# A graph kernel whose source-sorted edges are padded to one tile of 128 instead of two

**Profile.** How to read it: one execution, slowest core, us unless ns; L and a number is a source line. 1 busy time by engine, 2 the same in 40 slices (tenths; PEclk the granted TensorE clock), 3 DMA queues, 4 the chain that set the end, 5 groups by cost and what they waited for, 6 DMA issues and landing times. The chain is left out here.

```text
span 8746.4 us, 194271 instructions
## 1 busy us (share of the span) xinstructions
PE 4978.1 (57%) x44832; PEld 4141.3 (47%) x44833; DVE 5251.2 (60%) x18608; ACT 3827.2 (44%) x11245; POOL 6308.4 (72%) x6844
## 2 busy tenths in 40 slices
PE   0222222222388888888874544444444478878887
PEld 0111111111277777777763444444444366657776
DVE  6666666666677777777766222222222377778888
ACT  3000000000277777777772222222222255558887
POOL 0777777777377777777762777777777766659998
PEclk9999999999999999999996555555555598889999
DMA  4222222222143333333350222222222233328887
GB/s 154 56 56 56 56 56 56 56 56 56 57 157 79 79 78 79 78 79 78 79 70 25 80 79 79 79 79 79 79 79 79 80 71 71 72 65 209 207 207 196
DMA packets 904035, 762.88 MB, mean 87 GB/s; under 512 B 352948, under 2 KB 810867, under 8 KB 903988
## 3 DMA queue, kind: packets, MB, share of 16 engines
q1 hardware_dynamic: 692698, 392.17, 18.0%
q0 software_dynamic: 188224, 341.43, 13.5%
q10 hardware_dynamic: 23066, 28.74, 0.9%
HBM read 479.93 MB, written 281.95 MB: 87 GB/s over the span
## 5 line engine op out<-in xcount | busy, mean ns | idle before, releaser
L1022 POOL DMA_INDIRECT layer_bt<-table_b,layer_row x1708 | 1682.0, 985 | 650.7 <-issue 508.0
L1357 POOL DMA_INDIRECT rows_by_target<-send_msg,send_want x1708 | 1644.5, 963 | 668.9 <-issue 519.8
L592 POOL DMA_INDIRECT rows_by_source<-sort_edge,sort_row_i x1612 | 1567.1, 972 | 682.9 <-issue 481.2
L1421 PE MATMUL send_ps_x<-lut_x,send_hot_t 128*128 x5124 | 896.7, 365 | 1069.7 <-ACT send_msg L1382 1059.2
L1421 PEld LDWEIGHTS send_ps_x<-lut_x,send_hot_t 128*128 128x128 bf16 x5124 | 685.8, 139 | 1235.0 <-issue 1181.5
L1401 DVE COPY send_msg<-send_ps_x 128x384 f32<-128x384 f32 x427 | 238.1, 558 | 1586.8 <-DMA rows_by_target<-send_msg,send_want 1586.8
L1203 PE MATMUL layer_ps_ag<-lut,layer_hot_t 128*128 x5124 | 873.8, 277 | 374.5 <-DVE layer_pre L1113 369.9
L553 PE MATMUL sort_pre<-sort_hot,earlier_b 128*128 128x392 bf16 x403 | 204.1, 506 | 1539.4 <-DVE sort_hot L491 1539.4
L573 ACT ACTIVATE sort_edge<-sort_lo 128x12 f32 (+1 forms) x403 | 87.5, 217 | 1922.3 <-DMA sort_edge<-edge_attr 1876.8
L1786 POOL TENSOR_SCALAR target_hot<-iota,target_dest,target_weight 128x128 f32<-128x128 f32 x902 | 784.6, 876 | 103.6 <-DVE target_weight L1874 96.4
L553 PEld LDWEIGHTS sort_pre<-sort_hot,earlier_b 128*128 128x128 bf16 x403 | 42.1, 104 | 1624.4 <-DVE sort_hot L491 831.5
(11 more groups left out here) (237 smaller groups left out, 13397.5 us busy)
## 6 DMA issues: line engine op xcount, KB each, us to landing
target_msg<-rows_by_target SPq DMA_DIRECT2D x451, 256.0 KB, 3.8
weights_row<-rows_by_target SPq DMA_DIRECT2D x451, 136.0 KB, 2.6
layer_row<-rows_by_source SPq DMA_DIRECT2D x427, 140.0 KB
target_line<-sources_by_target SPq DMA_DIRECT2D x451, 128.0 KB, 3.4
sort_edge<-edge_attr SPq DMA_DIRECT2D x402, 140.0 KB, 2.4
layer_bt<-table_b,layer_row POOLq DMA_INDIRECT x1708
rows_by_target<-send_msg,send_want POOLq DMA_INDIRECT x1708, 2.4
rows_by_source<-sort_edge,sort_row_i POOLq DMA_INDIRECT x1612, 2.4
```

Source lines behind the costliest of these rows:

```text
L592: nc.gpsimd.indirect_dma_start(c.rows_s[:, :], bass.IndirectOffsetOnAxis(row_i[:, q, 0, j:j + 1], 0), edge[:, q, j, :], None).then_inc(edg ...
L1022: nc.gpsimd.indirect_dma_start(bt[:, q, j, :], None, c.tab_b[0:pl.n, :], bass.IndirectOffsetOnAxis(row_i[:, q, j, DST:DST + 1], 0)).then_i ...
L1357: nc.gpsimd.indirect_dma_start(c.rows_d[:, :], bass.IndirectOffsetOnAxis(want[:, q, j:j + 1], 0), msg[:, q, j, :], None).then_inc(sent[q], 16)
L1421: last = t_.matmul(ps_x[t][:, j, 0:W], hot_t[:, t, j * P:(j + 1) * P], c.lut_x[:, bass.ds(blocks[j // UNIT[0]] * (3 * W) + k * W, W)], sta ...
```

**Old kernel.**

| | us |
|---|---|
| median of 3 runs | 8734.85 |
| the profiled execution | 8748.28 |
| span of its records | 8746.4 |
| PE (TensorE) busy | 4978.1 |
| DVE (VectorE) busy | 5251.2 |
| ACT (ScalarE) busy | 3827.2 |
| POOL (GpSimd) busy | 6308.4 |

**Task.**

```python
# layer 0, per edge (src -> tgt), 65 edge features
ni, nj = x[src], x[tgt]
mask = edge_attr[:, 0:1] < 8
f = elu(concat([ni, nj, ni - nj, edge_attr[:, :65]]) @ Wf + bf) * mask
a = tanh((ni @ Wq) * (f @ Wk) * scale @ Wa)
s = exp(a) / exp(segment_sum(a, src))[src]
aggr = segment_sum(s * f, src)
out0 = (x + aggr) @ Wu + bu
# layer 1
ew = sigmoid(gelu(concat([x[row], x[col]]) @ w1 + b1) @ w2 + b2)
deg = segment_sum(ew with self loops, col); dinv = rsqrt(deg)
out1 = segment_sum((x @ conv_w)[row] * dinv[row] * ew * dinv[col], col) + conv_b
```

**Patch.** The unit of the source order becomes one tile, so there are 1659 units in 415 groups (1660 tiles). VectorE and TensorE load four block numbers a group where they loaded two, and VectorE adds four sums of 129 columns to the accumulator where it added two. Layer 0's sums of a group no longer alternate between two PSUM banks by group: tiles 0 and 1 go to one bank, 2 and 3 to the other, in every group, so TensorE waits for all adds of the group before. `sum_up` is moved behind `look_up` in TensorE's order. The pre-activation is added in place in PSUM; the products get an SBUF tile of their own. The block numbers lie in two tiles instead of one. The target order is not touched.

```diff
-UNIT = (2, 4)
+UNIT = (1, 4)
...
-        c.blk = sb("blk", [1, 2, pl.map], i32)
+        c.blk = [sb(f"blk{k}", [1, -(-n // P) * P], i32) for k, n in enumerate(pl.units)]
...
-                link(v.tensor_scalar(odd[:, :], last_run[:, 0, :], 1, None, ALU.bitwise_and))
-                link(v.tensor_scalar(last_run[:, 0, :], last_run[:, 0, :], 1, 8, ALU.logical_shift_right, ALU.logical_shift_left))
+                link(v.tensor_scalar(odd[:, :], last_run[:, 0, :], G // UNIT[0] - 1, None, ALU.bitwise_and))
+                link(v.tensor_scalar(last_run[:, 0, :], last_run[:, 0, :], 2, 9, ALU.logical_shift_right, ALU.logical_shift_left))
...
-        pre = s.sb("pre", [P, 2, G, d])
+        prod = s.sb("prod", [P, 2, G, d])
...
-                    a.activation(feat[:, t, :, :], pre[:, t, :, :], ACT.Exp, bias=c.minus_1[:, 0:1]).then_inc(ex_ready, 1)
+                    a.activation(feat[:, t, :, :], ps_ag[t][:, :, 0:d], ACT.Exp, bias=c.minus_1[:, 0:1]).then_inc(ex_ready, 1)
...
-                    v.tensor_tensor(dest, dest, ps_sum[at.slot(2)][:, j * ZW:(j + 1) * ZW], ALU.add).then_inc(added, 1)
+                    v.tensor_tensor(dest, dest, ps_sum[j // 2][:, j % 2 * ZW:(j % 2 + 1) * ZW], ALU.add).then_inc(added, 1)
...
-                    wait(dve, dot_ready, at.g(ahead + 1 - 2))
-                    v.tensor_tensor(pre[:, t, :, :], ps_ag[t][:, :, 0:d], bt[:, q, :, :], ALU.add).then_inc(pre_ready, 1)
+                    v.tensor_tensor(ps_ag[t][:, :, 0:d], ps_ag[t][:, :, 0:d], bt[:, q, :, :], ALU.add).then_inc(pre_ready, 1)
...
-                    v.scalar_tensor_tensor(feat[:, t, :, :], feat[:, t, :, :], 1.0, pre[:, t, :, :], ALU.min,
+                    v.scalar_tensor_tensor(feat[:, t, :, :], feat[:, t, :, :], 1.0, ps_ag[t][:, :, 0:d], ALU.min,
...
-                    v.scalar_tensor_tensor(pre[:, t, :, :], feat[:, t, :, :], 1.0, ps_ag[t][:, :, d:2 * d],
+
+                    wait(dve, dot_ready, at.g(ahead + 1 - 2))
+                    v.scalar_tensor_tensor(prod[:, t, :, :], feat[:, t, :, :], 1.0, ps_ag[t][:, :, d:2 * d],
...
-                    v.tensor_reduce(dot[:, t, :], pre[:, t, :, :], AX.X, ALU.add).then_inc(dot_ready, 1)
+                    v.tensor_reduce(dot[:, t, :], prod[:, t, :, :], AX.X, ALU.add).then_inc(dot_ready, 1)
...
-                    wait(pe, added, at.g(ahead + 1 - 2) * PER + 1 if at.groups is None or at.u + ahead >= 2 else 0)
+                    pe.wait_ge(added, at.g(ahead) * G + 1)
                     for j in range(G):
-                        b, k = j // UNIT[0], j % UNIT[0]
-                        last = t_.matmul(ps_sum[t][:, b * ZW:(b + 1) * ZW], hot[:, q, j, :], z[:, t, j, :],
-                                         start=(k == 0), stop=(k == UNIT[0] - 1))
+                        last = t_.matmul(ps_sum[j // 2][:, j % 2 * ZW:(j % 2 + 1) * ZW], hot[:, q, j, :], z[:, t, j, :],
+                                         start=True, stop=True)
                     last.then_inc(sums_ready, 1)
...
                     if at.has(5):
                         turn_attr(at, 5)
+                    if at.has(4):
+                        look_up(at, 4)
                     if at.has(1):
                         sum_up(at, 1)
-                    if at.has(4):
-                        look_up(at, 4)
                     if at.has(5):
                         turn_hot(at, 5)
```

More of the change, by code:

```diff
@@ L94, in gnn @@
         c.iota_b = sb("iota_b", [P, P], bf16)
-        c.minus_half = sb("minus_half", [P, P])
+        c.minus_half = sb("minus_half", [P, nb])
         c.part = sb("part", [P, 1])
@@ L246, in _ @@
                 v.tensor_scalar(c.part1[:, :], c.part_i[:, :], 1, None, ALU.add).then_inc(s_const, 1)
-                v.tensor_scalar(c.minus_half[:, :], c.iota_i[:, :], -1.0, -0.5, ALU.mult, ALU.add).then_inc(s_const, 1)
+                v.tensor_scalar(c.minus_half[:, :], c.iota_i[:, 0:nb], -1.0, -0.5, ALU.mult, ALU.add).then_inc(s_const, 1)
                 v.tensor_scalar(c.dump_s[:, :], c.part_i[:, :], pl.dump[0], None, ALU.add).then_inc(s_const, 1)
@@ L341, in _ @@
                 sp.wait_ge(s_blkw, 32)
-                sp.dma_start(c.blk[0:1, :, :], c.blk_dram.rearrange("(a k) r -> a k r", a=1)).then_inc(s_blkr, 16)
-                sp.wait_ge(s_blkr, 16)
+                for k in range(2):
+                    sp.dma_start(c.blk[k][0:1, :], c.blk_dram[k:k + 1, 0:c.blk[k].shape[1]]).then_inc(s_blkr, 16)
+                sp.wait_ge(s_blkr, 32)
             @block.vector
@@ L926, in load_blocks @@
     n = len(regs)
-    eng.load(regs, c.blk[0:1, key, bass.ds(at.g(ahead) * n, n)])
+    eng.load(regs, c.blk[key][0:1, bass.ds(at.g(ahead) * n, n)])
     return [eng.snap(r, min_val=0, max_val=c.nb - 1) for r in regs]
@@ L958, in layer0_edges @@
     PER = G // UNIT[0]
+    assert UNIT[0] == 1
     with Scope(nc, "layer0") as s:
@@ L1594, in add_degrees @@
                     first = at.i * UNROLL + (at.u // BATCH - 1) * BATCH
-                    dve.load(regs, c.blk[0:1, 1, bass.ds(first, BATCH)])
+                    dve.load(regs, c.blk[1][0:1, bass.ds(first, BATCH)])
                     blocks = [dve.snap(r, min_val=0, max_val=nb - 1) for r in regs]
@@ L1882, in body @@
                     if at.has(0) and at.u % UB == 0:
-                        dve.load(regs, c.blk[0:1, 1, bass.ds(at.g(), UB)])
+                        dve.load(regs, c.blk[1][0:1, bass.ds(at.g(), UB)])
                         for k, reg in enumerate(regs):
```

**After the run.** New time over old: 1.0687, so slower.

The kernel after takes 9336.55 us (median of 4 runs, 9317.53 to 9352.9) against 8735.82 us (4 runs): a ratio of 1.0687 with a 95% interval of 1.066 to 1.0714. It is slower by 6.9%, where 1.3% faster was forecast.

A forecast was written before the change was run, and what follows sets the result against it. GpSimd's issue of indirect DMAs was taken to bound layer 0 and the send pass. From 8735.82 us, 12 x (5.16 + 5.07) = 123 us goes, with some us allowed for a slipping pace: 8618 us, range 8598 to 8665.

The forecast's parts named there:

- 12 groups fewer in layer 0 and in the send pass: Both stages that walk the source order: 12 of 427 groups go at an unchanged pace, 12 x (5.16 + 5.07) = 123 us.
- The step that failed: TensorE in layer 0: sums behind the lookups leave its work the same; its 0.85 us wait a group for products absorbs it.
- VectorE's room: Layer 0: two more adds and block numbers take 0.8 to 1.0 of VectorE's 1.12 us wait, staying just inside 5.16 us.
- The forecast's way to slower: Layer 0: VectorE's or TensorE's turn passes GpSimd's, 5.6 us a group, about 8795 us; slower by over 0.2% had chance 0.05.
- Writing the pre-activation to PSUM changes no operation's size: Layer 0: adding the pre-activation in PSUM was taken to leave every operation's size unchanged.

**Why the prediction was wrong.**

The forecast was 8618 us, in a range of 8598 to 8665; the time was 9336.55 us. Its sum was 12 groups fewer in layer 0 and in the send pass, at GpSimd's pace. That held in the send pass; in layer 0 GpSimd no longer set the pace, because one step on what is added failed.

- **The step that failed: moving the sums behind the lookups on TensorE would leave its work the same and be absorbed by its wait of 0.85 us a group.** The work did stay the same, but the order closed a loop. VectorE's one-hots for group n+5 reuse the buffer of group n+1 (four buffers) and so wait for that group's sums. With the sums behind the lookups, which wait for this round's products, products, lookups, sums, one-hots and the next features, pre-activation and products follow each other one at a time. At the full clock that takes 6.34 us a group, against the 5.16 us in which GpSimd issues four gathers. **This is the main cause.** The order alone, put into the kernel before, took it from 8755.66 to 9617.51 us. Six one-hot buffers instead of four, with all the rest of the change kept, brought the kernel to 8617.13 us, beside 8755.66 us before the change on the same chip; the loop body of twelve groups that went with those buffers gave 9474.26 us when it stood with four. The wait was checked for length, and not for who would wait for the end of the work that was moved.
- **The clock, which the forecast left out, adds to it.** The loop leaves TensorE idle twice in a group, 1.06 us before the transposes and 0.89 us before the lookups in the period shown. Its granted clock fell from 0.99 on average to 0.93: it is 1.00 (2.4 GHz) from 3407 to 3412 us and 0.50 (1.2 GHz) from 3505 to 3508 us. A group with such a dip took up to 9.6 us, since lookups and sums are on the loop. Transposes that feed nothing, put into the first gap, raised the clock to 0.98 and saved about 136 us. The clock is not the main cause: with six one-hot buffers it was 0.94, and the kernel was fast. In its section "A second HAM failure mode: psum-queue depth-cycling" the page "TensorE: Matmul & The Clock Gate" of the Trainium skill says of one kernel that TensorE idled briefly between its groups of matmuls so often that the clock swung between its half and its full level. These runs agree, with 0.93 against 0.98 for the same loop with more and with less idle time.
- **The account of layer 0.** It goes from 2214.5 us (first to last gather) to 2845.3 us in the profiled runs. Twelve groups fewer are 12 x 5.19 = 62 us less; 415 groups at 6.35 instead of 5.19 us are 481 us more; the rest, about 210 us, is the lower clock and the turns of the loop (some 0.45 us in each fourth group, so about 47 us). The send pass goes from 2164.2 to 2098.6 us, 66 us less where 61 was forecast. The target pass, untouched, took 23 us more.
- **VectorE's room held.** Two more adds a group and four block numbers were to take 0.8 to 1.0 us of its 1.12 us of waiting. Its busy time went from 3.93 to 4.52 us a group, and the idle time between its adds from none to 0.28 us, together 0.87 us. With six buffers it ran its groups in 4.7 to 4.8 us between the turns of the long loop body, without waiting for gathers; with the turns it came to 5.11 us, so that VectorE, not GpSimd, set the pace there, by about 0.1 us a group. The forecast's way to slower was a VectorE or TensorE that is full; neither was, at 66% and 70% busy. Slower came by a wait between them.
- **The shared bank pair was passed over in the sum.** It makes the sums wait for all adds of the group before. With the sums put back ahead of the lookups, and the pair kept, the kernel took 9461.05 us: another loop, 6.69 us in the period read and 7.11 us a group on average, through adds, sums, lookups, pre-activation and products. So putting the order back does not mend the change, while more one-hot buffers with the order of the change do.
- **"Writing the pre-activation to PSUM changes no operation's size" was wrong too, the other way.** GpSimd's gather issue fell from 986 to 946 ns. That part alone, put into the kernel before, brought the mean issue to 950 ns and the time from 8751.5 to 8684.86 us. Of these 67 us, 59 lie in layer 0, where 1708 gathers at 36 ns make 61. In the change it shows nothing, as GpSimd no longer bounds layer 0. In its section "Who interferes with whom" the page "SBUF — State Buffer" of the Trainium skill says that a VectorE instruction with two SBUF inputs gets in the way of a GpSimd instruction that reads SBUF. The trace before agrees: a gather issue that started while VectorE limited the features from two SBUF tiles took 1.26 us, its neighbours 0.95 to 1.00, and all 134 long issues of a stretch of 1700 us started at that operation.

With the loop opened the kernel comes to 138 us less than before, near the forecast's 117, but that closeness is luck. The 12 groups and the faster gathers together would give more; against them stand the turns of the longer loop body (layer 0 took 2127 us, where 415 of the 427 groups that took 2156 us with the pre-activation in PSUM alone would make 2095) and a target pass that is 9 us longer.

**What to carry to other kernels.**

Before moving work in an in-order engine's program, follow every semaphore that its end raises: a buffer with as many slots as the pipeline has stages between writer and reader has no slack, and a wait that never showed (1.2 us in a stretch of 1700 us) becomes the critical one when its producer moves behind work that depends on this round's results. When no engine is full and each waits for another in every group, add up the start-to-start distances along the waits until the same line comes again: that sum, and not any busy time, is the pace. Once a loop runs through TensorE, its gaps can also lower its clock, so the loop costs more than its length at the full clock.

**What the runs showed that was not expected.**

- Moving a tile that VectorE reads beside a second SBUF operand to PSUM made GpSimd's indirect DMAs 4% quicker to issue (986 to 950 ns), and the whole kernel 0.7% faster.
- Useless work on TensorE saved 1.5% (about 9357 to 9220.86 us), through the clock.
- A longer loop body has a price at its turn. With bodies of twelve groups VectorE once idled 2.94 us before the features with no semaphore to blame, and TensorE and ScalarE show like stalls (up to 4.3 and 3.5 us); with bodies of four VectorE's idle time there is 0.3 us. The waits of the six-buffer run, from 2600 to 4300 us:

```profile
DVE layer_feat L1108 <- issue: 82.6, 28, 3.3
```

That is 28 turns in 332 groups, 2.95 us each. VectorE never waits for the gathers in this kernel, so these turns hold layer 0 at 5.11 us a group. What a shorter body would give with more one-hot buffers was not run.

- The target pass, which the change does not touch, took 855.2 us before and 877.8 us after, from its first one-hot to its last. It is about 878 us in the two other runs with one-tile units and short bodies, 864 us in the two with long bodies, and 855 us in the two built on the kernel before. Each of these is one execution of its kernel, and the three values go with the kind of kernel; the cause stays open.
